# A wait between VectorE's products, and a later place for the next tile's field turns and first transposes

**Profiler page.** How to read it: one execution, slowest core, us unless ns; L and a number is a source line. 1 busy time by engine, 2 the same in 40 slices (tenths; PEclk the granted TensorE clock), 3 DMA queues, 4 the chain that set the end, 5 groups by cost and what they waited for, 6 DMA issues and landing times.

```text
span 465.1 us, 12914 instructions
## 1 busy us (share of the span) xinstructions
PE 424.2 (91%) x5266; PEld 313.5 (67%) x5266; DVE 370.8 (80%) x632; ACT 254.1 (55%) x526; POOL 290.9 (63%) x272
## 2 busy tenths in 40 slices
PE   2774879978999999999999899999999799999997
PEld 1454436755877687768677587768776577778787
DVE  3999899979598896889688887898789776879431
ACT  2214037675376737675666637673767457663651
POOL 5778788777877777778777777778787720000000
PEclk9979779999999999999999999999999899999999
DMA  8933765664535653555455553656355444546000
GB/s 248 405 87 88 209 194 156 181 195 135 173 92 177 173 165 109 176 172 175 126 165 166 166 171 112 178 167 180 100 172 167 123 146 124 160 146 181 4 1 0
DMA packets 32634, 70.52 MB, mean 152 GB/s; under 512 B 10888, under 2 KB 16976, under 8 KB 32448
## 3 DMA queue, kind: packets, MB, share of 16 engines
q1 hardware_dynamic: 22864, 64.45, 44.7%
q0 software_dynamic: 8576, 4.41, 5.3%
q10 hardware_dynamic: 1136, 0.86, 0.8%
HBM read 13.44 MB, written 0.00 MB: 29 GB/s over the span
## 4 chain that ended last, share of the span: by engine, by line
POOL 60%; PE 18%; issue 18%; ACT 2%; DMA 1%; DVE 0%; POOLq 0%
POOL x L376 60%; PE acc L439 7%; PE gram L456 4%; PE misc L467 3%; PE fresh L425 1%; PE misc L498 1%; DMA x<-in_tbl,ids 1%; PE misc L477 1%; DMA ids<-in_ids 1%; PE misc L488 0%; ACT tok L617 0%; PE misc L490 0%; ACT g_sum L662 0%; PE gram L477 0%; ACT x_apart L629 0%
## 5 line engine op out<-in xcount | busy, mean ns | idle before, releaser
L376 POOL DMA_INDIRECT x<-in_tbl,ids x268 | 290.7, 1085 | 84.5 <-issue 81.4
L439 PE MATMUL acc<-prod,w_pair 117*32 117x256 f32 (+1 forms) x3584 | 205.8, 387 | 9.3 <-DVE prod L907 5.9
L439 PEld LDWEIGHTS acc<-prod,w_pair 117*32 117x32 f32 (+1 forms) x3584 | 114.7, 112 | 91.8 <-issue 18.2
L907 DVE TENSOR_TENSOR prod<-arrays 117x512 f32<-117x512 f32 x192 | 123.7, 683 | 21.9 <-DMA arrays<-xt 21.9
L907 DVE TENSOR_TENSOR prod<-xt,arrays 117x512 f32<-117x512 f32 x192 | 124.5, 687 | 8.1 <-DMA arrays<-xt 7.9
L456 PE MATMUL gram<-x_apart,tok 128*103 128x156 f32 x512 | 74.3, 298 | 0.1
L456 PEld LDWEIGHTS gram<-x_apart,tok 128*103 128x103 f32 x512 | 68.0, 169 | 3.4 <-issue 3.1
L657 ACT ACTIVATE m_sum<-gram 64x640 f32<-64x640 f32 (+1 forms) x62 | 42.4, 684 | 44.5 <-PE gram L456 39.4
L662 ACT ACTIVATE g_sum<-gram 32x384 f32<-32x384 f32 (+2 forms) x155 | 63.3, 409 | 1.8
L629 ACT ACTIVATE x_apart<-tok 32x312 f32<-32x312 f32 x128 | 60.1, 469 | 3.5 <-DVE x_apart L933 1.6
L640 ACT ACTIVATE xt<-fresh 117x512 f32<-117x512 f32 x64 | 35.0, 595 | 45.5 <-PE fresh L425 45.5
(11 more groups left out here) (74 smaller groups left out, 211.0 us busy)
## 6 DMA issues: line engine op xcount, KB each, us to landing
arrays<-xt SPq DMA_DIRECT2D x288, 156.0 KB
left<-xt SPq DMA_DIRECT2D x64, 156.0 KB
x<-in_tbl,ids POOLq DMA_INDIRECT x268, 2.4
prod<-in_head_tables SPq DMA_DIRECT2D x4, 512.0 KB, 7.5
w_layer<-in_w_layer SPq DMA_DIRECT2D x1, 1280.0 KB, 14.3
prod<-in_head_ids SPq DMA_DIRECT2D x2, 512.0 KB, 9.2
prod<-in_head_ids SPq DMA_DIRECT2D x2, 384.0 KB, 6.7
kept_ids<-in_kept_ids ACTq DMA_DIRECT2D x6, 128.0 KB
```

Source lines behind the costliest of these rows:

```text
L376: pool.indirect_dma_start(out=x[:, part % RING, i, :], out_offset=None, in_=ap[f"tbl_{f}"], in_offset=bass.IndirectOffsetOnAxis(ap=ids[:, ...
L439: last = nc.tensor.matmul(acc[s * D:(s + 1) * D, half * ACC:(half + 1) * ACC], w_pair[0:rows, k, half * HH:(half + 1) * HH], by_s[:, s, :, :],
L907: nc.vector.tensor_tensor(prod[0:rows, quarter % 2, k, lo:hi], operands[0][:, lo:hi], operands[1][:, lo:hi], ALU.mult).then_inc(prod_ready ...
```

**Starting point.**

- time, median of 3 runs: 462.37 us (461.92 to 463.65)
- the profiled execution: its own time, its span: 466.88 us, 465.1 us
- PE busy: 424.2 us (91%)
- DVE busy: 370.8 us (80%)
- ACT busy: 254.1 us (55%)
- POOL busy: 268 gathers, mean and median of one: 290.9 us (63%), 1.085 us, 0.944 us
- shares of the chain that ended last: POOL, PE, issue: 60%, 18%, 18%
- half a product on DVE (117 x 512, fp32): 0.683 to 0.687 us
- a product of two halves, from its start to its end: 1.27 to 1.32 us
- from a product's start to the next one's, where nothing waits: 1.20 to 1.25 us
- transposes of tile 0 and 1 start at: 69.95, 79.81, 89.17, 98.88 us

**Task.**

```python
e = stack([tbl_f[ids[:, f]] for f in range(39)], axis=1)        # (1024, 39, 32)

def cin(h0, h, W):                                              # all pairs of fields
    return einsum('bid,bjd,ijk->bkd', h0, h, W.reshape(F0, Fi, 128))

conv1 = cin(e, e, W1)                                           # (1024, 128, 32)
hidden1, final1 = conv1[:, :64], conv1[:, 64:]
conv2 = cin(e, hidden1, W2)
z = sum(concatenate([final1, conv2], axis=1), axis=2)           # (1024, 192)
h = concatenate([z, dense_ctx], axis=1)
h = maximum(h @ W_top1 + b_top1, 0)
h = maximum(h @ W_top2 + b_top2, 0)
y = h @ W_top3
```

**Change tried.** VectorE now waits, ahead of each product but the first of a quarter, until both halves of the product before it have been written. Of the next tile's three field parts, the first is still turned at the start of the second quarter (`q == 1`); the second, which stood right behind the first, now stands behind the turn of that quarter's sums, after the third product. The third part moves in the same way within the third quarter (`q == 2`). In the third quarter TensorE's transposes, the first of the next tile, come behind the tower's first layer and the gram's sums; in the other quarters they stay. On ScalarE the copy of the third part now follows the tower's `relu1`.

```diff
@@ TensorE
-                if quarter + 2 < end:
+                if quarter + 2 < end and q != 2:
                     transposes(quarter + 2)
                 if t >= 2 and q == 0:
                     tower3(t - 2)
...
                 if 1 <= quarter < end - 1:
                     gram_sums(quarter - 1, 0)
                     gram_sums(quarter - 1, 1)
+                if quarter + 2 < end and q == 2:
+                    transposes(quarter + 2)
                 if HEAD <= t + 1 < TILES and q == FIND_IN:
                     find_kept(t + 1)
@@ ScalarE
                 set_apart(quarter)
+                if t + 1 < TILES and q == 1:
+                    copy_fields(t + 1, 0, CUT)
+                if t >= 1 and q == 2:
+                    relu1(t - 1)
                 if t + 1 < TILES and q == 2:
                     copy_fields(t + 1, CUT, GOES)
-                if t + 1 < TILES and q == 1:
-                    copy_fields(t + 1, 0, CUT)
                 if quarter + 2 < end:
                     keep_transposes(quarter + 2)
...
-                if t >= 1 and q == 2:
-                    relu1(t - 1)
@@ VectorE, multiply
                     if quarter >= 2:
                         dve.wait_ge(main_done, quarter - 1)
+                else:
+                    dve.wait_ge(prod_ready[k - 1], 2 * quarter + 2)
                 rows = ROWS_OF[k]
@@ VectorE, the loop over quarters
                 if t + 1 < TILES and q == 1:
-                    for c in range(CUT):
-                        turn_fields(t + 1, c)
-                if t + 1 < TILES and q == 2:
-                    for c in range(CUT, GOES):
-                        turn_fields(t + 1, c)
+                    turn_fields(t + 1, 0)
...
                         if k == TURN_BEHIND:
                             turn_hidden(quarter)
+                            if t + 1 < TILES and 1 <= q < GOES:
+                                turn_fields(t + 1, q)
```

**Effect.** New time over old: 1.0456, so slower.

| | before | after |
|---|---|---|
| time | 463.01 us (median of 4 runs beside the changed kernel) | 486.22 us (485.17 to 486.62, 4 runs) |
| span of the profiled execution | 465.1 us | 482.1 us |

The changed kernel is slower: its time over that of the kernel before is 1.0456, 95% interval 1.0411 to 1.0501.

The account below looks back on a forecast made before the run. The prediction took TensorE to bound the middle of the kernel. From 462.4 us it took 10.3 at the transposes, added 5 for `hidden` and 2.4 for first-tile pauses: 459.5 us, between 454 and 465.5.

Parts of the forecast that it names:

- a gain of 10.3 us at the transposes: TensorE's 11 waits ahead of the transposes, 10.3 us in all, would be taken back nearly whole.
- 7.4 us of new costs: New waiting of `hidden` for the turn of the sums, 5 us, and waits between products in the first tile, 2.4 us.
- TensorE bounds the middle of the kernel: Mid-kernel, TensorE goes from stage to stage almost without a gap and loses time ahead of the transposes, 10.3 us.
- Tower and gram were to fill TensorE: In the third quarter, tower and gram occupy TensorE during the copy, moving the transposes back by about 3.8 us.
- The new wait for the turn of the sums: Ahead of `hidden`: later transposes and three pauses exceed 3.05 us of slack, about 0.8 us in some six tiles, 5 us.
- The pause: VectorE's wait between products: about 0.1 us each, 0.6 us a quarter, costing 2.4 us in the first tile.
- it would shorten the gathers: Waits between VectorE's products should shorten gathers, mean 1.085 us against median 0.944, helping only where a part is late.
- `pick_kept` behind a turn: In the largest wait, `pick_kept` stood behind VectorE's 3.30 us in an unlanded part's turn, and the transposes needed it.
- The way to a slower kernel that I named: Late `xt` and pauses together hold `hidden` by 2 us in seven tiles, 14 us against 10.3; with first tile 468 us.

Follow-up runs that it names:

- the pause alone: The kernel before with only VectorE's wait between products added: 468.75 us, 1.0124 times the kernel before.

**Why the prediction was wrong.**

The prediction was 459.5 us, a gain of 10.3 us at the transposes less 7.4 us of new costs. The kernel took 486.22 us, 4.56% more than before (4.11 to 5.01).

**The main cause** of the changed kernel's time is a loop of waits that the change made too long, most of all by its part in the third quarter: the next tile's third field part turned behind the turn of the sums, and that tile's first transposes behind tower and gram. The chain that ended last shows it. Before, gathers made up 60% of it; after, it holds none, but VectorE (28%), the issue and the landing of DMAs (16% each, nearly all of them shifts of `xt`), TensorE (16%) and ScalarE (6%), and no turn of a field part waited for a gather. By the turn of the first part of tile 5 the changed kernel had lost 16.1 us (276.16 against 260.03 us). With the third quarter put back as before, 11.8 us of these were gone (264.37 us), and the kernel took 476.9 us, 2.26% over the kernel before (1.59 to 2.93) instead of 4.56%.

**How it costs time.** `xt` of the next tile's first quarter needs the transposes, its shifted arrays need DMAs, and the three products that follow stand ahead of VectorE's turn of the sums, without which TensorE can't start the next `hidden`. In the changed kernel one such path, from one turn of the sums (190.22 us) to the `hidden` behind the next (207.69 us), took 17.47 us; in the kernel before the transposes began at 181.09 us, and `hidden` at 197.22 with 3.05 us to spare. From the end of the third quarter's `hidden` to the start of the next tile's first it was 16.56 us before (180.66 to 197.22) and 19.76 us after (187.93 to 207.69): 3.2 us for this tile.

**The gathers stand close behind.** They follow each other with about 0.30 us between them and waited for no engine in any run. Wherever the turns or the transposes had moved they grew longer, to a mean of 1.124 to 1.168 us from 1.085; with the pause alone it was 1.086. In the changed kernel the last one ended at 394.54 us instead of 375.70. After the last gather the kernels with 60% or more of gathers in that chain took 81.6 to 90.0 us more, so that with these gathers and no loop the changed kernel would still have a span of some 476 to 485 us (an estimate from these numbers), against 465.1 before and 482.1 measured. For the same reason the runs with parts of the change do not measure what each part adds to the loop. The third quarter's part alone made the kernel before 5.94% slower (4.41 to 7.47), but there the last tile's second part landed 20.3 us later than before, of a span that grew by 20.9, and gathers make up 62% of the chain. What lengthens the gathers is not shown.

**The step that failed first** was that TensorE bounds the middle of the kernel, so that nearly all of the 10.3 us it waits ahead of the transposes would be taken back. Up to 364.41 us the chain that ended last in the kernel before is made of gathers and the pauses between them; TensorE's waits ahead of that are not on it, and turning a part later does not make it land earlier. Behind that point the last part, turned from 378.80 to 379.79 us after a wait for its landing, was copied at 383.58, so that less than 4 us could be won before the landing would hold the kernel (an estimate).

Nor did the waits go. Tower and gram were to fill TensorE while the copy is made. They do fill it, but the copy now ends later than they do (192.91 against 192.04 us in the tile shown): it waits for the third part, which stands behind the turn of the sums, and that needs the quarter's `hidden` to be finished. The transposes still waited 0.93 to 2.04 us in six of the third quarters, and 7.36 us in the first tile, which has no tower of an earlier tile to fill the time. In all, TensorE's waits ahead of the transposes rose from 10.3 to 20.0 us (15.4 and 4.6).

**The second step that failed** was a wait I left out. In the second quarter ScalarE copies the first two parts ahead of writing `xt`, and its list is in order; with the second part turned behind the sums' turn, ScalarE stood in that copy for 11.89 us in the first tile, and `xt` came 5.11 us after its transposes began instead of 0.73. The chain that ended last passes through that copy in later tiles too (at 178.08 and 231.08 us). Its cost was not isolated: with the copy moved behind `xt` the changed kernel turned the first part of tile 5 6.2 us earlier, and then waited for gathers, 1.168 us in the mean, and took 483.92 us.

**The new wait for the turn of the sums** was foreseen in kind, at 0.8 us for each of six tiles, 5 us. The prediction's own terms, 3.8 us of tower and gram and three pauses of 0.1 less 3.05 us of slack, give 1.05; and the transposes, 0.43 us behind the third quarter's `hidden` before and 5.04 us after, moved back by 4.6 us in the tile shown. The wait was 7.7 us in seven waits, 1.1 us each, and up to 2.44 us: in the tile with that wait, the first product came 8.11 us after `xt` was finished (194.79 to 202.90) where it had been 6.28 us (182.92 to 189.20), and the pauses lie on it too. What makes those DMAs land later I did not settle. With only the late transposes and the tower's `relu1` ahead of the third part's copy, `hidden` waited 12.3 us in eight waits (3.1 us in one before), and the kernel took 3.14% longer (1.18 to 5.1).

**The pause** was put at 2.4 us, in the first tile. By itself it cost 1.24% (0.71 to 1.77), 3.3 to 8.2 us of 463, with runs that overlap those of the kernel before; in the changed kernel, where VectorE often waits for something else, leaving it out brought 483.99 us in place of 486.22, which the intervals do not tell apart. That it would shorten the gathers failed: with the pause alone the mean gather took 1.086 us, against 1.085 before.

**What was right.** `pick_kept` behind a turn did hold the transposes of the second quarter, where the profile named ScalarE's copy. With one part ahead of it, in the changed kernel, those waits are 0.53 to 1.19 us, 4.6 us in all, where the kernel before had four, 0.44 to 2.92 us, 7.3 us in all. The gain is there, and the longer loop takes more than it. The way to a slower kernel that I named, late `xt` and pauses that hold `hidden` by 2 us in seven tiles, was one part of the mechanism, at 1.1 us; it left out that the transposes themselves would wait, the second quarter's copy, and the longer gathers.

**What stays open.** With the third quarter as before, the pause and the second part's later turn still cost 2.26%. There the turns waited 33.4 us for gathers, and the last part was turned 12.3 us later than before, after a wait of 7.50 us for its landing (391.08 against 378.80 us). So it is the gathers that hold this kernel, and what made them longer (1.130 us in the mean) is open. What the second part's later turn costs by itself was not run.

**What to carry to other kernels.**

Look first at the chain that ended last: waits of an engine that is not on it win nothing when they go, and when one limit is taken away the next one, here the gathers, sets the time. Before an operation is moved back in one engine's list, follow what it releases round to the engine where it started: here turn, copy, transposes, `xt`, DMAs, products and the next turn form a path through three engines and SyncE's DMAs with only 3.05 us of slack, and moving the transposes back by 4.6 us in the tile shown broke it in seven tiles. Filling an engine while it waits gains nothing if the thing that it waits for is moved back as well. And look at what stands behind each new wait in the in-order list of every engine that shares the moved data, not only of the engine that the change edits.

**What the runs showed of the hardware.**

The pause alone left the mean length of a gather as it was and changed its spread: the median went from 0.944 to 1.017 us and the longest from 3.98 to 3.14 us. The long gathers lie beside products, and many short ones do too. Between 70 and 360 us of the kernel before, 14 gathers took more than 1.5 us, each beside VectorE's products for at least 45% of its time; 158 took less than 0.96 us, and 71 of these lay beside products for more than 95% of theirs. Two stretches of the kernel before, both with VectorE busy throughout:

```profile
184.17 0.94 POOL L376 DMA_INDIRECT x<-in_tbl,ids  x1 [0.30 <-issue]
184.81 1.32 DVE L907 TENSOR_TENSOR prod<-xt,arrays 117x512 f32<-117x512 f32 x2
185.42 0.94 POOL L376 DMA_INDIRECT x<-in_tbl,ids  x1 [0.30 <-issue]
186.06 1.32 DVE L907 TENSOR_TENSOR prod<-arrays 117x512 f32<-117x512 f32 x2
```

```profile
217.18 1.57 POOL L376 DMA_INDIRECT x<-in_tbl,ids  x1 [0.30 <-issue]
...
218.01 1.24 DVE L907 TENSOR_TENSOR prod<-arrays 117x512 f32<-117x512 f32 x2
219.05 2.83 POOL L376 DMA_INDIRECT x<-in_tbl,ids  x1 [0.30 <-issue]
219.18 1.27 DVE L907 TENSOR_TENSOR prod<-xt,arrays 117x512 f32<-117x512 f32 x2
```

The same products stand beside gathers of 0.94 us in one and of 1.57 and 2.83 us in the other. The Trainium skill, SBUF — State Buffer, section "SBUF: two separate sides", says that VectorE and GpSimd share a pair of ports under an exclusive lock, and that an instruction of VectorE with two SBUF inputs holds it against one of GpSimd that reads SBUF. The gathers of 2.83 us would fit a lock; those of 0.94 us in the midst of products show that not every product held one up, so what sets the long ones is open here. In the changed kernel nothing waited for a gather, although their mean rose to 1.155 us; with the third quarter's part alone it rose to 1.160 us, and VectorE did wait.
